# Deeper load and store buffers, and scores behind the key projections in a cross-batch attention

### Which function is being tuned?

```python
xn = _layernorm(x)                                   # x: (8, 4096, 1024)
x = x + _L0_attn_ref(xn) + _L0_ffn_ref(xn, ...)
# in _L0_attn_ref: q = k = v = xn in 16 heads of 64
w = softmax(causal(q @ k.T / sqrt(64))); out = w @ v
# in _L0_ffn_ref: S, B = x.shape[:2] = (8, 4096); H = 4, hd = 256
q, k, v = split(x @ Wqkv.T + bqkv)
scores = einsum('bhqd,bhkd->bhqk', q, k) / sqrt(hd)  # over the 8 batch rows
o = einsum('bhqk,bhkd->bhqd', softmax(scores), v)
y = _layer_norm(x + o @ Wo.T + bo); z = _layer_norm(y + _moe(y))
x = x + _L1_attn_ref(_layernorm(x)) + _L1_ffn_ref(_layernorm(x))
```

### Which lines change?

The layer norm's load buffers go from three to five, the causal attention's output buffers from two to four, and the cross-batch attention's load buffers from three to four. Of the weight conversion jobs 116 instead of 100 are issued in the causal attention, and the rest in each eighth iteration. In the cross-batch attention PE does the scores of pair `it - 1` after the key projections of the iteration and ahead of the value job; the probability transposes come ahead of both. Only where `it` is a multiple of 8 do the scores stay ahead of the key projections.

```diff
-    xb = [P.sbuf(f"lnx{u}_{i}", [128, D], F32, es=pes) for i in range(3)]
+    xb = [P.sbuf(f"lnx{u}_{i}", [128, D], F32, es=pes) for i in range(5)]
...
-                if t >= 3:
-                    sy.wait_ge(c_nrm.h, t - 2)
-                ld.c(t).inc(sy.dma_start(out=xb[t % 3][:, :], in_=src(t)), 16)
+                if t >= 5:
+                    sy.wait_ge(c_nrm.h, t - 4)
+                ld.c(t).inc(sy.dma_start(out=xb[t % 5][:, :], in_=src(t)), 16)
...
-    ao = [P.sbuf(f"at_ao{u}_{i}", [128, 4 * 128], BF16, es=pes) for i in range(2)]
+    ao = [P.sbuf(f"at_ao{u}_{i}", [128, 4 * 128], BF16, es=pes) for i in range(4)]
...
-                    if g >= 2:
-                        v.wait_ge(c_st.c(g).h, 16 * ((g - 2) // 2 + 1))
+                    if g >= 4:
+                        v.wait_ge(c_st.c(g).h, 16 * ((g - 4) // 4 + 1))
...
-    xb = [P.sbuf(f"hx{u}b{i}", [128, 2 * D], F32, es=pes) for i in range(3)]
+    xb = [P.sbuf(f"hx{u}b{i}", [128, 2 * D], F32, es=pes) for i in range(4)]
...
-                if p >= 3:
-                    sy.wait_ge(c_nrm.h, 2 * (p - 2))
+                if p >= 4:
+                    sy.wait_ge(c_nrm.h, 2 * (p - 3))
...
-                if 0 <= it < NP and it % 4 == 3:
+                if 0 <= it < NP and it % 8 == 3:
                     wc.begin(gp, 1)
...
+            def scores(p):
+                te.wait_ge(c_te.h, 2 * p + 2)
+                if p >= 1:
+                    te.wait_ge(c_ex.h, p)
+                if p % 8 == 0:
+                    te.wait_ge(c_re.h, 36 * (p // 8 + 1))
+                te.matmul(ps_s[:, 0:256], id_bf[:, :], maskp[:, :], start=True, stop=False)
+                for k in range(NDC):
+                    te.matmul(ps_s[:, 0:256],
+                              rF[(p // 8) % 2][:, k * 1024 + (p % 8) * 128: k * 1024 + (p % 8) * 128 + 128],
+                              xT[p % 2][:, k * 256:(k + 1) * 256], start=False, stop=False)
+                c_sm.inc(te.matmul(ps_s[:, 0:256], cF[(p // 8) % 2][0:1, (p % 8) * 128:(p % 8) * 128 + 128],
+                                   ones1[0:1, 0:256], start=False, stop=True))
...
-                p = it - 1
-                if 0 <= p < NP:
-                    te.wait_ge(c_te.h, 2 * p + 2)
...
                     c_pp.inc(te.transpose(ps_p[:, 128:256], pn[p % 2][:, 128:256], id_bf[:, :]))
+                if it % 8 == 0 and 1 <= it <= NP:
+                    scores(it - 1)
                 for (ch, i) in r_jobs(it):
                     k_, nr = NR[(ch, i)]
...
+                if it % 8 and 1 <= it <= NP:
+                    scores(it - 1)
                 n = v_job(it)
...
-            emit_l0_attn(P, xnF, xnV, sc_attnT, wq, wk, wv, sc_q, sc_xnF, wc, 100)
+            emit_l0_attn(P, xnF, xnV, sc_attnT, wq, wk, wv, sc_q, sc_xnF, wc, 116)
```

More of the change, by code:

```diff
@@ L253, in emit_ln0 @@
     ptp = [P.psum(f"lnp{u}_{i}", [128, D], BF16, es=pes) for i in range(3)]
-    ld = Slots(P, f"ln_ld{u}", 3)
+    ld = Slots(P, f"ln_ld{u}", 5)
     c_ini = Ctr(P, f"ln_ini{u}")
@@ L366, in _ @@
                 if t < NPT:
-                    v.wait_ge(ld.c(t).h, 16 * (t // 3 + 1))
+                    v.wait_ge(ld.c(t).h, 16 * (t // 5 + 1))
                     if t >= 3:
@@ L370, in _ @@
                     for g in range(2):
-                        c_st.inc(v.bn_stats(stt[t % 3][:, g * 6:(g + 1) * 6], xb[t % 3][:, g * 512:(g + 1) * 512]))
+                        c_st.inc(v.bn_stats(stt[t % 3][:, g * 6:(g + 1) * 6], xb[t % 5][:, g * 512:(g + 1) * 512]))
                     v.wait_ge(c_st.h, c_st.n)
@@ L382, in _ @@
                             v.wait_ge(c_v.h, p - 2)
-                    c_nrm.inc(v.tensor_scalar(xtm[p % 3][:, :], xb[p % 3][:, :],
+                    c_nrm.inc(v.tensor_scalar(xtm[p % 3][:, :], xb[p % 5][:, :],
                                               mv[p % 3][:, 0:1], rs[p % 3][:, 0:1], ALU.subtract, ALU.mult))
@@ L453, in emit_l0_attn @@
     c_do = Ctr(P, f"at_do{u}")
-    c_st = Slots(P, f"at_st{u}", 2)
+    c_st = Slots(P, f"at_st{u}", 4)
     tri = P.c("m01")[:, 384:512]
@@ L567, in store @@
                     out=sc_attnT[qc * NQ:(qc + 1) * NQ, j * 128:(j + 1) * 128].rearrange("(b p) c -> p b c", p=128),
-                    in_=ao[g % 2][:, :].rearrange("p (b c) -> p b c", b=4)), 16)
+                    in_=ao[g % 4][:, :].rearrange("p (b c) -> p b c", b=4)), 16)
             sc.wait_ge(c_ic.h, 1)
@@ L579, in _ @@
             store(63)
-            sc.wait_ge(c_st.c(0).h, c_st.c(0).n)
-            sc.wait_ge(c_st.c(1).h, c_st.c(1).n)
+            for i in range(4):
+                sc.wait_ge(c_st.c(i).h, c_st.c(i).n)
         @blk.vector
@@ L601, in _ @@
                         c_do.inc(v.tensor_tensor(
-                            ao[g % 2][:, :].rearrange("p (b a c) -> p b a c", b=4, a=2)[:, :, a, :],
+                            ao[g % 4][:, :].rearrange("p (b a c) -> p b a c", b=4, a=2)[:, :, a, :],
                             po[:, :, 0:64], bass.AP(rc[a], 0, [[4, 128], [1, 4], [0, 64]]), ALU.mult))
@@ L643, in emit_mha_core @@
     ps_r = [P.psum(f"hPr{u}_{i}", [128, 512], F32, es=pes) for i in range(2)]
-    xld = Slots(P, f"h_xl{u}", 3)
+    xld = Slots(P, f"h_xl{u}", 4)
     qld = Slots(P, f"h_ql{u}", 2)
@@ L715, in _ @@
             for p in range(NP):
-                if p >= 3:
-                    sy.wait_ge(c_nrm.h, 2 * (p - 2))
+                if p >= 4:
+                    sy.wait_ge(c_nrm.h, 2 * (p - 3))
                 xld.c(p).inc(sy.dma_start(
-                    out=xb[p % 3][:, :].rearrange("r (a c) -> r a c", a=2),
+                    out=xb[p % 4][:, :].rearrange("r (a c) -> r a c", a=2),
                     in_=x_il[p * 256:(p + 1) * 256, :].rearrange("(a r) c -> r a c", a=2)), 16)
@@ L913, in _ @@
                 if 0 <= p < NP:
-                    v.wait_ge(xld.c(p).h, 16 * (p // 3 + 1))
+                    v.wait_ge(xld.c(p).h, 16 * (p // 4 + 1))
                     for a in range(2):
@@ L917, in _ @@
                             c_st.inc(v.bn_stats(stt[p % 2][:, a * 12 + g * 6: a * 12 + g * 6 + 6],
-                                                xb[p % 3][:, a * D + g * 512: a * D + (g + 1) * 512]))
+                                                xb[p % 4][:, a * D + g * 512: a * D + (g + 1) * 512]))
                     v.wait_ge(c_st.h, c_st.n)
@@ L937, in _ @@
                     for a in range(2):
-                        c_nrm.inc(v.tensor_scalar(xt[p % 6][:, a * D:(a + 1) * D], xb[p % 3][:, a * D:(a + 1) * D],
+                        c_nrm.inc(v.tensor_scalar(xt[p % 6][:, a * D:(a + 1) * D], xb[p % 4][:, a * D:(a + 1) * D],
                                                   mv[p % 2][:, 2 * a:2 * a + 1], rs[p % 2][:, a:a + 1],
```

### What did one profiled run look like?

One profiled execution on the slowest core, in us unless ns is written; L12 is line 12 of the kernel. 1 busy time (PEld: TensorE's weight loads), 2 busy tenths in 40 slices (PEclk: granted clock), 3 DMA queues, 4 the chain that ended last, 5 costly groups with the idle time before them and its releaser, 6 DMA issues. The chain is left out here.

```text
span 7343.5 us, 131078 instructions; the slowest of 8 cores (7194.9 to 7343.5 us)
## 1 busy us (share of the span) xinstructions
PE 6289.4 (86%) x48910; PEld 3440.9 (47%) x48910; DVE 1804.5 (25%) x3509; ACT 2893.2 (39%) x4809; POOL 1316.3 (18%) x1547
## 2 busy tenths in 40 slices
PE   4777777777777859999995899899999999999998
PEld 3333333345555436666663344444444444444443
DVE  5111111167677620000001665100110010001001
ACT  3888888877777013333332333201121021012110
POOL 4000000023322133333333443100000000000000
PEclk9898988999999979999997999999999999999999
DMA  5999999178875643533422332522232232224222
GB/s 161 128 116 114 114 115 107 38 183 210 199 207 177 174 172 126 216 126 127 153 85 80 133 131 94 198 81 75 83 136 75 80 111 107 75 75 132 79 77 95
DMA packets 377397, 911.70 MB, mean 124 GB/s; under 512 B 97059, under 2 KB 187989, under 8 KB 346776
## 3 DMA queue, kind: packets, MB, share of 16 engines
q0 software_dynamic: 206720, 546.30, 33.1%
q1 hardware_dynamic: 125736, 317.17, 13.4%
q10 hardware_dynamic: 44336, 39.85, 1.9%
HBM read 1363.45 MB, written 257.69 MB: 221 GB/s over the span
## 5 line engine op out<-in xcount | busy, mean ns | idle before, releaser
L1830 PE MATMUL ml8p<-ml8h,ml8w 128*128 128x512 bf16 x8192 | 1768.7, 379 | 4.8 <-ACT ml8h L1852 3.3
L1830 PEld LDWEIGHTS ml8p<-ml8h,ml8w 128*128 128x128 bf16 x8192 | 801.3, 98 | 972.2 <-issue 6.6
L577 ACT ACTIVATE at_pb<-at_ps,at_nc 128x1024 bf16<-128x1024 f32 (+3 forms) x1152 | 1111.5, 1076 | 176.7 <-PE at_ps L487 169.3
L1852 ACT ACTIVATE ml8g<-ml8p,scols 128x512 bf16<-128x512 f32 x256 | 176.4, 689 | 1597.1 <-PE ml8p L1830 1597.1
L2117 ACT ACTIVATE mo6h<-mo6p,mo6b 128x128 bf16<-128x128 f32 x1248 | 428.6, 370 | 752.1 <-PE mo6p L2074 537.3
L2074 PE MATMUL mo6p<-mo6x,mo6w 128*128 128x128 bf16 x9984 | 638.2, 221 | 97.3 <-issue 59.9
L1796 DVE TENSOR_SCALAR ml8w<-ml8w 128x4096 bf16<-128x4096 bf16 x160 | 196.4, 1227 | 2052.3 <-DMA ml8w<-k1u 1643.8
L2074 PEld LDWEIGHTS mo6p<-mo6x,mo6w 128*128 128x128 bf16 x9984 | 595.0, 99 | 183.6 <-issue 124.5
L503 PE MATMUL at_po<-xnV,at_pb 128*128 128x65 bf16 x8448 | 492.6, 202 | 162.1 <-DVE at_ao L601 99.1
L2086 PE MATMUL mo6s<-mo6w,mo6h 128*128 128x512 bf16 x2496 | 599.7, 382 | 12.5 <-issue 12.1
L487 PE MATMUL at_ps<-xnF 64*128 64x512 bf16 (+3 forms) x2304 | 465.6, 394 | 141.3 <-ACT at_pb L577 123.9
(11 more groups left out here) (260 smaller groups left out, 6592.3 us busy)
## 6 DMA issues: line engine op xcount, KB each, us to landing
sc_wb<-W POOLq DMA_DIRECT2D x128, 1024.0 KB, 41.0
hx4b<-x_il SPq DMA_DIRECT2D x128, 1024.0 KB
ml8w<-k1u POOLq DMA_DIRECT2D x128, 1024.0 KB
ml8w<-k2u POOLq DMA_DIRECT2D x32, 1024.0 KB
ml8w<-sc_wd SPq DMA_DIRECT2D x96, 256.0 KB
lnx<-x_mine SPq DMA_DIRECT2D x32, 512.0 KB
rn7b<-x_mine SPq DMA_DIRECT2D x32, 512.0 KB
sc_x1T<-rn7i ACTq DMA_DIRECT2D x32, 512.0 KB
```

The lines of the kernel that those rows point to most:

```text
L577: c_exp.inc(sc.activation(heads(pb[tl.n % NPB], tl.b0), heads(ps_s[tl.n % 2], tl.b0), AF.Exp, scale=0.125, bias=negc[:, 0:1]))
L1830: r = te.matmul(ps[g % 4][:, :], wb[w % 3][:, k * 128:(k + 1) * 128], src[:, k * TB + half * NQ: k * TB + (half + 1) * NQ], start=(k == 0) ...
L1852: c_ev.inc(sc.activation(dst[:, i * TB + half * NQ: i * TB + (half + 1) * NQ], ps[g % 4][:, :], AF.Relu, scale=scols[:, ly:ly + 1]))
```

### How long did it take before?

| what | value |
|---|---|
| median of three runs | 7329.95 us |
| profiled execution, its own time | 7345.07 us |
| span of the slowest core (core 1) | 7343.5 us |
| spans of the other cores | 7194.9 to 7299.9 us |
| busy: PE, ScalarE, VectorE, GpSimd | 86%, 39%, 25%, 18% |
| window 400 to 1200 us (causal attention): ScalarE, PE busy | 667.44, 603.08 of 800 us |
| window 2000 to 2300 us (cross-batch attention): PE, ScalarE, VectorE busy | 226.13, 223.31, 215.58 of 300 us |
| 0 to 150 us, VectorE's waits for `x_mine` | 24.6 us in 17 waits |
| DMA share of engines, 1000 to 1200 us; 1350 to 1450 us | 1.02 to 1.03; 0.04 to 0.06 |

### Did it help?

The kernel now needs 1.6% more time.

The kernel became slower: 7482.97 us against 7378.41 us (medians of five executions each), a ratio of 1.0155 with a 95% interval of 1.0099 to 1.0211. In two of the five executions of either kernel one die ran at a lower clock (8022 to 8062 us); the ratio and all that follows leave those executions, or the cores of that die, out. The remaining three have a mean of 7344.0 us before and 7458.2 us after, a rise of 114 us; the interval leaves open whether that is more or less than 2%. The profiled executions took 7345.07 us before and 7455.76 us after.

What follows compares the result with a forecast made beforehand. The prediction took ScalarE to set the pace in the cross-batch attention. It summed 7330 + 85 (scores exposed) - 30 (deeper buffers, fewer conversions) - 10 (layer norm) = 7375 us, 8 in 10 between 7290 and 7450.

Steps and rivals of the forecast that it cites:

- Scores move out of ScalarE's shadow: Cross-batch attention: scores (about 1.3 us), until now under ScalarE's xT copy, become exposed ahead of the value projection ScalarE awaits.
- that term, +85 us: Cross-batch attention: value projection starts about 0.7 us later, 0.9 where a bias row follows; over 105 iterations about +85 us.
- Deeper load buffers and fewer conversions give back 30 us: Cross-batch attention: VectorE waits 173.7 us for x_il, but only about 30 us of gain reach the end.
- The layer norm gains 10 us: Layer norm, with deeper load buffers: may give 10 us, counted as -10 us in the sum.
- The gain of the causal attention is eaten: Causal attention: 56.4 us of store waits vanish, but the query load queues behind four unfinished conversions, some 40 us; no gain.
- The strongest way to the other side: Cross-batch attention: ScalarE absorbs the scores in existing idle time, only the gains remain, time about 7270 us; no chance of its own.

### Why was the prediction right in its mechanism and too low in its sum?

The prediction said 7375 us, a rise of 45 from 7330, and 8 in 10 between 7290 and 7450. The time rose by 114 us, to 7458.2 us (means of three executions each), and lies above that range. The main cause is the new order of PE's work in the cross-batch attention: it costs 128 us, 55 of them through a lower clock of TensorE. Point by point:

- **Scores move out of ScalarE's shadow: right, and the main cause.** In the cross-batch attention ScalarE sets the pace. PE used to do the scores while ScalarE copied the transposed input (1.95 us); now it does them after the key projections, ahead of the value projection (the value job) for which ScalarE waits. With the scores alone put back into their old place the stage took 901.1 us instead of 1029.2, so this order costs 128 us. ScalarE's wait for the value job went from 0.66 us (iterations with a fifth key job, a bias row) and 1.05 us (without one) to 1.9 us at the full clock and 2.9 to 3.5 us where the clock fell to half.
- **The step that failed is the size of that term, +85 us, worked out at one clock; it measured 128 us.** The forecast moved the value job's start by 0.9 us in the 45 iterations with a bias row and by 0.7 in the 60 without one. At the full clock the exposure is 0.96 us in iterations with a bias row (7.98 against 7.02) and 0.47 without one (7.16 against 6.69). That makes 45 x 0.96 + 60 x 0.47 = 71 us, somewhat under the forecast. What the sum lacked is TensorE's clock. The new order leaves PE idle for one stretch of 2.1 to 2.7 us in most iterations, where the old one had several of about 1 us and less, and the granted clock between 1600 and 2250 us, 0.99 to 1.00 with the scores put back and 0.98 to 0.99 in the kernel before, was 0.91 to 0.93. That is a share of the time at 1.2 instead of 2.4 GHz, and then the scores and the value job, both now on the path, take longer (the value job's eight matmuls 1.89 us instead of 1.05): an iteration with a bias row had a median of 9.31 us instead of 7.97. With 24 matmuls that nobody reads in PE's idle stretch the clock was back at 1.00 and the stage at 973.8 us instead of 1028.8: 55 us for the clock. 71 and 55 us make up the 128 but for 2.
- The Trainium skill's page "TensorE: Matmul & The Clock Gate", in its section "HAM oscillation — how this bites in real kernels", describes matmul bursts between waits that find the clock throttled again. The traces agree in kind: 0.92 with the idle stretch, 1.00 with the stretch filled. That page's example waits for transfers, and longer; here PE waits for an eviction.
- **Deeper load buffers and fewer conversions give back 30 us: right.** Without the new order, the stage went from 935.6 to 901.1 us, of which 22 are the buffers' (913.3 us with the buffers alone). The 173.7 us that VectorE had waited for the stage's input were indeed mostly off the path. With the deeper buffers alone the kernel took 7213.24 us against 7345.07 before; there the next stage also started 69 us earlier (1366.5 against 1435.1).
- **The layer norm gains 10 us: about right where it arises, but it did not reach the end.** The first output of the causal attention came 8 to 19 us earlier on the eight cores (163.7 to 154.0, 162.8 to 147.0 and 166.1 to 146.8 on three of them). The next stage started later all the same, for the reason that follows.
- **The gain of the causal attention is eaten by the 16 conversions of expert weights that were moved into it: right in kind, too mild in size.** Its last store came 62 us earlier, but the next stage started 16 us later than before (1451.3 against 1435.1 us), where the forecast, with the layer norm's gain, had it some 10 us earlier. The way it happened was another. The forecast had the query load queue behind four unfinished conversions. In the trace the stage does not begin until the last conversion has landed (issued at 1437.39, landed 20.6 us later, start at 1460.19); the query load behind it then takes its usual time (10.1 us from its issue to the first matmul on it, 8.9 before). With the conversions back in their old split, and the scores too, the next stage started at 1366.5 us, 4 us after the last store.
- **The strongest way to the other side, that ScalarE's idle time absorbs the scores, did not come.** ScalarE's wait for the value job between 1500 and 2300 us rose from 80 to 89 us to 199 to 203 us (three cores). PE's wait for the exp ahead of the scores did shrink, from 95 to 103 us to 9 us on the same cores, without any gain in time.

The sum of the mean spans is then +128 (order) - 34 (buffers, fewer conversions) + 16 (start) + 28 (later stages) = +138 us; the time rose less because the slowest core stood 97 us above the mean before (7343.5 against 7246.2 us) and 70 us after (7454.2 against 7384.5). The 28 us of the later stages, which the change does not touch, are not explained. With the scores put back these stages were 15 us over the kernel before, and with the buffers alone 20 us; the mean span of the kernel before itself ranged from 7246 to 7292 us over seven executions, so that much can vary from one to the next, but one trace of it does not show whether it did.

### What carries over to other kernels?

When an in-order engine is given its work in another order, ask what each piece lay in the shadow of, and not only whether the engine has idle time: PE was idle before and after, and yet 1.3 us moved from under a copy to ahead of an awaited result. Price work that comes onto the path at both levels of TensorE's clock (here 71 us at the full one, 128 as it ran), and look at whether the new order leaves PE idle for longer. Transfers put into a stage whose engine time is about to shrink can become its end: count them to the last landing, not to the last issue (here 21 to 36 us later).

### What did the runs show of the hardware?

- With one idle stretch of PE of 2.1 to 2.7 us in most iterations the granted clock was 0.91 to 0.93; with that stretch filled by 1.5 us of unread matmuls it was 1.00, and the stage was 55 us shorter with more work in it.
- Less work for PE can go with a lower clock: with half of the scores left out in the new order the granted clock was 0.88 to 0.91 on the eight cores, against 0.91 to 0.93 with whole scores. In the old order the same cut left it at 0.98 to 1.00.
- The causal attention of this kernel did not end before the weight conversions that GpSimd had issued in it had landed, though the code of that stage has no wait for the last four: the next stage started 23 to 38 us after the last issue and 2.1 to 2.2 us after the last landing on the eight cores. What holds it until then no run shows.
